# Three gates on a batch of images: six tiles' row sums on TensorE, another tail, and the spatial gates in DRAM as part, row, column

### What does this kernel compute?

```python
mean = x.mean(axis=(0, 2, 3), keepdims=True)
var = x.var(axis=(0, 2, 3), keepdims=True)
x_norm = (x - mean) * rsqrt(var + EPS) * bn_w + bn_b        # per channel
_zpool(z) = stack([z.max(axis=1), z.mean(axis=1)], axis=1)
_gate(z, w, b) = sigmoid(conv7x7(_zpool(z), w) + b)
x1 = transpose(x_norm, (0, 2, 1, 3)); o1 = transpose(_gate(x1, wH, bH) * x1, (0, 2, 1, 3))
x2 = transpose(x_norm, (0, 3, 2, 1)); o2 = transpose(_gate(x2, wW, bW) * x2, (0, 3, 2, 1))
o3 = _gate(x_norm, wS, bS) * x_norm                          # the spatial gate: one value for each pixel
return x + gamma * (o1 + o2 + o3) / 3
```

### Which lines change?

Six tiles instead of five have their row sums made by TensorE, and the ten others are all folded down to 16 pixels by GpSimd. `via_s` has the order part, row, column instead of row, part, column, so that a part's 16 rows are one stretch of 4096 bytes. In the last image each group's gates are fetched up to three steps earlier, VectorE adds 8 units instead of 6, and the products of those from step 14 on are put into the PSUM tensor `turn_ps`.

```diff
-    GROUP = (1, 4, 7, 10, 13)
+    GROUP = (1, 4, 6, 9, 11, 14)
-    GROUPED = (8, 6, 6, 6, 6)
-    COPIES = {GROUP[1] + 1: (0, 1), GROUP[3] + 1: (2, 3), GROUP[4] + 2: (4,)}
+    GROUPED = (6, 6, 4, 6, 4, 6)
+    COPIES = {GROUP[1] + 1: (0, 1), GROUP[3] + 2: (2, 3), GROUP[5] + 1: (4, 5)}
...
+    S_ROWS_LAST = {4 * g - 7 if 4 * g > 7 else 0: g for g in range(1, GROUPS) if g != GROUPS // 2}
+    S_ROWS_LAST[min(FIRST_S)] = GROUPS // 2
...
-    DVE_ADDS = range(TAIL + 1, 2 * TILES, 4)
+    DVE_ADDS = range(TAIL + 2, 2 * TILES, 3)
+    APART = max(STACK_NEW.keys() & set(range(UNITS - LEAD, TAIL + 6))) + 1
...
-        via_s = nc.dram_tensor("via_s", (H, PARTS, W), BF16, kind="Internal").ap()
+        via_s = nc.dram_tensor("via_s", (PARTS, H, W), BF16, kind="Internal").ap()
...
+        def apart(s, last):
+            return last and s in DVE_ADDS and s >= APART
+        def product_unit(s, last):
+            return turn_ps[:, :, :].rearrange("p b q -> p (b q)") if apart(s, last) else scaled_unit(s, last)
...
-                    sp.dma_start(via_s[OUT_ROWS[part], :, b * W // 2:(b + 1) * W // 2],
+                    sp.dma_start(via_s[:, OUT_ROWS[part], b * W // 2:(b + 1) * W // 2].rearrange("a r w -> r a w"),
                                   ws_parts[b * H // 2:(b + 1) * H // 2, :, C // 2:]).then_inc(s_left, 16)
...
-                rows = pix[SROW:KROWS, g % 2, :].rearrange("a (r w) -> a r w", w=W)
-                gate_s = via_s[g * GROWS:(g + 1) * GROWS].rearrange("r a w -> a r w")
-                sp.dma_start(rows, gate_s).then_inc(s_rows[g % 2], 16)
+                sp.dma_start(pix[SROW:KROWS, g % 2, :],
+                             via_s[:, g * GROWS:(g + 1) * GROWS].rearrange("a r w -> a (r w)")
+                             ).then_inc(s_rows[g % 2], 16)
...
+                    if s in S_ROWS_LAST and last:
+                        g = S_ROWS_LAST[s]
+                        sp.wait_ge(gates_ready, unit(j, 2 * g - 2, 0) if g > 1 else unit(j, 0, 0))
+                        spread_gate_s(j, g)
...
                     if not (first and i < 2):
-                        pool.wait_ge(fold_used, folds(n, i) - (i > 0))
+                        pool.wait_ge(fold_used, folds(n, i) - 1)
...
-                    if third(i):
-                        pool.wait_ge(fold2_ready, folds(n, i + 1))
-                        pool.tensor_tensor(folded2[:, b, :, :, 0:W // 8], folded2[:, b, :, :, 0:W // 8],
-                                           folded2[:, b, :, :, W // 8:W // 4], ALU.add).then_inc(fold3_ready, 1)
+                    pool.wait_ge(fold2_ready, folds(n, i + 1))
+                    pool.tensor_tensor(folded2[:, b, :, :, 0:W // 8], folded2[:, b, :, :, 0:W // 8],
+                                       folded2[:, b, :, :, W // 8:W // 4], ALU.add).then_inc(fold3_ready, 1)
...
                         dve.tensor_reduce(wsum[:, :, k * ROWS:(k + 1) * ROWS],
-                                          folded2[:, i % 2, :, :, 0:W // 8 if third(i) else W // 4], AX.X, ALU.add
+                                          folded2[:, i % 2, :, :, 0:W // 8], AX.X, ALU.add
                                           ).then_inc(fold_used, 1)
...
-                dve.tensor_tensor(unit_px, gates_ps[:, f, :], unit_px, ALU.mult).then_inc(gated, 1)
+                if apart(2 * r + f, last):
+                    dve.wait_ge(w_stacked, STACKS * (half_count(j, LOW) + 1))
+                    dve.wait_ge(dve_added, dve_adds(2 * r + f))
+                dve.tensor_tensor(product_unit(2 * r + f, last), gates_ps[:, f, :], unit_px, ALU.mult
+                                  ).then_inc(gated, 1)
...
-                        dve.tensor_tensor(image[:, r, f, :], image[:, r, f, :], scaled_unit(s, last), ALU.add
+                        dve.tensor_tensor(image[:, r, f, :], product_unit(s, last), image[:, r, f, :], ALU.add
                                           ).then_inc(dve_added, 1)
```

More of the change, by code:

```diff
@@ L57, in triple_gate_kernel @@
     IDENTS = 11
-    GROUP = (1, 4, 7, 10, 13)
+    GROUP = (1, 4, 6, 9, 11, 14)
     FOLDED = [k for k in range(TILES) if k not in GROUP]
-    GROUPED = (8, 6, 6, 6, 6)
-    COPIES = {GROUP[1] + 1: (0, 1), GROUP[3] + 1: (2, 3), GROUP[4] + 2: (4,)}
+    GROUPED = (6, 6, 4, 6, 4, 6)
+    COPIES = {GROUP[1] + 1: (0, 1), GROUP[3] + 2: (2, 3), GROUP[5] + 1: (4, 5)}
+    assert (TILES - len(GROUP)) % 2 == 0
     assert sum(GROUPED) == UNITS
@@ L140, in triple_gate_kernel @@
         folded2 = fold2.rearrange("p b (f r w) -> p b f r w", f=HALVES, w=W // 4)
-        grouped = [normed[:, 0, 1, t * C:(t + 1) * C] for t in range(4)] + [gates_sb[:, C:2 * C]]
+        grouped = [normed[:, 0, 1, t * C:(t + 1) * C] for t in range(4)] + [gates_sb[:, C:2 * C], gates_sb[:, 2 * C:3 * C]]
         h_total = normed[:, 1, 1, TPX - C:TPX]
@@ L289, in folds @@
             return n * len(FOLDED) + i
[L291 to L296, removed]
         OUT_ROWS = {UP: slice(0, H // 2), LOW: slice(H // 2, H)}
@@ L352, in spread_gate_s @@
                     sp.wait_ge(s_left, 32 * (half_count(m, g // PICKS) + 1))
-                rows = pix[SROW:KROWS, g % 2, :].rearrange("a (r w) -> a r w", w=W)
-                gate_s = via_s[g * GROWS:(g + 1) * GROWS].rearrange("r a w -> a r w")
-                sp.dma_start(rows, gate_s).then_inc(s_rows[g % 2], 16)
+                sp.dma_start(pix[SROW:KROWS, g % 2, :],
+                             via_s[:, g * GROWS:(g + 1) * GROWS].rearrange("a r w -> a (r w)")
+                             ).then_inc(s_rows[g % 2], 16)
                 skip = ROWS if g == 0 else 0
-                rows = pix[KROWS:KSAME, g % 2, skip * W:].rearrange("a (r w) -> a r w", w=W)
-                before = via_s[g * GROWS - ROWS + skip:(g + 1) * GROWS - ROWS].rearrange("r a w -> a r w")
-                sp.dma_start(rows, before).then_inc(s_rows[g % 2], 16)
+                before = via_s[:, g * GROWS - ROWS + skip:(g + 1) * GROWS - ROWS]
+                sp.dma_start(pix[KROWS:KSAME, g % 2, skip * W:], before.rearrange("a r w -> a (r w)")
+                             ).then_inc(s_rows[g % 2], 16)
             def step(j, here, after, first=False, last=False):
@@ L367, in step @@
                         pools_back(after)
-                    if s in S_ROWS and not (last and S_ROWS[s] == 0):
+                    if s in S_ROWS and not last:
                         spread_gate_s(j + 1 if S_ROWS[s] == 0 else j, S_ROWS[s])
+                    if s in S_ROWS_LAST and last:
+                        g = S_ROWS_LAST[s]
+                        sp.wait_ge(gates_ready, unit(j, 2 * g - 2, 0) if g > 1 else unit(j, 0, 0))
+                        spread_gate_s(j, g)
                     if goes(LEAVE_S, s, False, last):
@@ L602, in sweep1 @@
                         act.wait_ge(w_grouped, n * UNITS + sum(GROUPED[:last_t + 1]))
-                        to = grouped[4] if first_t == 4 else normed[:, 0, 1, first_t * C:(last_t + 1) * C]
+                        to = gates_sb[:, C:3 * C] if first_t == 4 else normed[:, 0, 1, first_t * C:(last_t + 1) * C]
                         act.activation(to, turn_ps[:, first_t // 2 % 2, 0:len(COPIES[k]) * C], ACT.Identity
@@ L692, in scale @@
                     act.wait_ge(c_summed, unit(N, 0, 0))
+                elif apart(before, last):
+                    act.wait_ge(gated, dve_units(j, before, last) + 1)
                 elif last and before in DVE_ADDS:
@@ L799, in sweep1 @@
                         i = FOLDED.index(k)
[L800 to L803, removed]
+                        dve.wait_ge(fold3_ready, folds(n, i + 1))
                         dve.tensor_reduce(wsum[:, :, k * ROWS:(k + 1) * ROWS],
-                                          folded2[:, i % 2, :, :, 0:W // 8 if third(i) else W // 4], AX.X, ALU.add
+                                          folded2[:, i % 2, :, :, 0:W // 8], AX.X, ALU.add
                                           ).then_inc(fold_used, 1)
```

### What did one profiled run look like?

The page is one execution under the profiler, slowest core; times in us unless marked ns, Lnnn a source line. Parts: engine busy times, 40 slices in busy tenths (PEclk is TensorE's granted clock), DMA queues, the critical chain, the costliest instruction groups (busy, mean ns, idle before and its releaser), DMA issues.

```text
span 2546.1 us, 56959 instructions
## 1 busy us (share of the span) xinstructions
PE 1982.2 (78%) x20344; PEld 1398.9 (55%) x20344; DVE 2421.5 (95%) x1730; ACT 1995.3 (78%) x2042; POOL 2242.0 (88%) x1304
## 2 busy tenths in 40 slices
PE   6998998998996777777777777777777777677774
PEld 6988898888884444444444444443443444334341
DVE  7999999999998999999999999999999999999996
ACT  5787787786885788888888788888878888788875
POOL 8999999999996689888898889888888898888978
PEclk9999999999997777776777677777776777767775
DMA  9999999899850599999999999999999999999985
GB/s 327 411 410 410 392 374 385 338 375 377 347 210 14 202 320 317 318 325 313 325 324 313 308 328 321 315 320 315 320 317 314 327 323 309 311 315 314 322 309 226
DMA packets 254637, 810.74 MB, mean 318 GB/s; under 512 B 48378, under 2 KB 59940, under 8 KB 254500
## 3 DMA queue, kind: packets, MB, share of 16 engines
q1 hardware_dynamic: 251096, 802.33, 89.2%
q10 hardware_dynamic: 3404, 6.30, 0.6%
HBM read 532.19 MB, written 276.34 MB: 318 GB/s over the span
## 4 chain that ended last, share of the span: by engine, by line
POOL 44%; DMA 23%; issue 18%; DVE 7%; SPq 4%; PE 2%; ACT 1%; POOLq 1%; ACTq 0%; DVEq 0%
POOL image L550 20%; DMA out<-image 17%; POOL scaled L498 12%; DMA image<-in_x 4%; POOL cmax_b L501 4%; DVE gates_ps L792 3%; POOL gates_sb L544 3%; SPq L311 1%; SPq L383 1%; DVE wmax L867 1%; DVE cmax_b L877 1%; PE conv_ps L1030 1%; DMA via_lines<-a_row_w 1%; POOL z_h L518 1%; DVE scaled L894 1%
## 5 line engine op out<-in xcount | busy, mean ns | idle before, releaser
L550 POOL TENSOR_TENSOR image<-image,scaled 128x1024 f32<-128x1024 f32 x419 | 988.4, 2366 | 185.8 <-DVE scaled L894 185.1
L644 ACT ACTIVATE normed<-image,small 128x1024 f32<-128x1024 f32 x512 | 632.1, 1236 | 200.7 <-DMA image<-in_x 151.9
L700 ACT ACTIVATE scaled<-image,small 128x1024 f32<-128x1024 f32 x496 | 612.4, 1235 | 83.1 <-POOL image L550 81.0
L867 DVE TENSOR_REDUCE wmax<-normed 128x16 f32<-128x2048 f32 x256 | 581.4, 2271 | 32.1 <-ACT normed L644 31.1
L1021 PE MATMUL csum_ps<-normed,mean_strip 128*32 128x128 f32 x8192 | 428.9, 345 | 220.4 <-ACT normed L644 201.2
L877 DVE TRANSPOSE_TENSOR_REDUCE cmax_b<-normed 128x64 f32<-128x2048 f32 x256 | 588.9, 2300 | 0.0
L792 DVE SCALAR_TENSOR_TENSOR gates_ps<-image,small,gates_ps 128x1024 f32<-128x1024 f32 x480 | 585.9, 1281 | 0.0
L597 ACT ACTIVATE pix<-image,small 128x2048 f32<-128x2048 f32 x256 | 513.6, 2006 | 45.6 <-issue 14.8
L894 DVE TENSOR_TENSOR scaled<-gates_ps,scaled 128x1024 f32<-128x1024 f32 x421 | 505.6, 1201 | 31.9 <-ACT scaled L700 28.0
L1021 PEld LDWEIGHTS csum_ps<-normed,mean_strip 128*32 128x32 f32 x8192 | 249.9, 133 | 458.9 <-ACT normed L644 366.2
L928 PE MATMUL conv_ps<-ident,image 128*128 128x128 f32 x4096 | 467.2, 274 | 9.6 <-DMA image<-in_x 9.6
(11 more groups left out here) (116 smaller groups left out, 1710.0 us busy)
## 6 DMA issues: line engine op xcount, KB each, us to landing
image<-in_x SPq DMA_DIRECT2D x256, 1024.0 KB, 9.9
out<-image SPq DMA_DIRECT2D x512, 512.0 KB, 5.3
image<-in_x SPq DMA_DIRECT2D x480, 512.0 KB, 5.0
kept_pools<-normed ACTq DMA_DIRECT2D x16, 384.0 KB, 4.4
z_h<-kept_pools SPq DMA_DIRECT2D x32, 128.0 KB, 3.6
pix<-via_s SPq DMA_DIRECT2D x240, 12.0 KB
bands<-via_lines SPq DMA_DIRECT2D x1, 2688.0 KB, 13.3
z_w<-kept_pools SPq DMA_DIRECT2D x16, 128.0 KB, 4.4
```

The costliest lines, as they stand in the source:

```text
L550: pool.tensor_tensor(image[:, r, f, :], image[:, r, f, :], product, ALU.add).then_inc(added, 1)
L644: act.activation(normed[:, k % 2, f, :], image[:, k, f, :], ACT.Identity, scale=col(A, f), bias=col(D, f)).then_inc(normed_ready, 1)
L700: act.activation(scaled_unit(s, last), image[:, r, f, :], ACT.Identity, scale=col(A3, f), bias=col(D3, f)).then_inc(scaled_ready, 1)
L867: dve.tensor_reduce(wmax[:, :, k * ROWS:(k + 1) * ROWS], normed[:, k % 2].rearrange("p f (r w) -> p f r w", w=W), AX.X, ALU.max).then_inc( ...
```

### How fast was the old version?

| | |
|---|---|
| time, median of 3 runs | 2538.56 us |
| the profiled execution, time / span | 2547.82 us / 2546.1 us |
| reading sweep with its start | 0 to about 780 us |
| gating sweep | about 840 to 2546 us |
| VectorE, ScalarE, GpSimd, TensorE, share of the span | 95%, 78%, 88%, 78% |
| 200 to 400 us: VectorE, GpSimd, TensorE busy | 195.5, 191.3, 174.2 us of 200 |
| 400 to 600 us: VectorE, GpSimd, TensorE busy; DMA share | 195.6, 192.0, 178.4 us of 200; 0.92 |
| 1400 to 2000 us: VectorE, GpSimd, TensorE busy; DMA share | 577.0, 524.8, 451.8 us of 600; 0.95 |
| 2470 to 2546 us: VectorE, GpSimd, TensorE busy | 56.4, 62.4, 38.4 us of 76 |
| DMA packets: all, under 512 bytes | 254637, 48378 |

### Did it help?

Faster: a run takes 0.99% less time than it did.

The changed kernel took 2512.05 us, the median of 4 runs (2510.07 to 2515.91), beside 2539.42 us of the kernel before (2530.41 to 2541.25). The ratio is 0.9901, with a 95% interval of 0.9875 to 0.9927: about 25 us, 1.0%, faster. The profiled execution took 2510.07 us, span 2508.3; it is shorter than the span before by 37.8 us, more than the medians say, because the profiled execution before was one of its longer ones. So lengths of stretches are compared only where they repeat from run to run.

The account below looks back on a forecast made before the run. It took GpSimd, beside VectorE, to bound the reading sweep, VectorE the gating sweep, and GpSimd's additions the tail. 2538.6 - 11 - 5 - 4 = 2518.6 us; predicted 2519 us, range 2502 to 2534.

Parts of the forecast that it names:

- all three of its terms: Gains forecast by stage: reading sweep 11 us, gating sweep 5 us, tail 4 us, all taken off 2538.6 us.
- Reading sweep, forecast 11 us: Reading sweep: GpSimd loses 0.7 us an image, period 47.0 to near 46.3 us, over 16 images about 11 us.
- GpSimd stays the bound, VectorE gets free: Reading sweep: VectorE's sums shrink 1.7 us an image, so GpSimd alone bounds it, near 46.3 us an image.
- Gating sweep, forecast 5 us: Gating sweep: fewer, longer gate-fetch pieces on a 95% busy DMA system take back 5 of VectorE's 54 us waiting, by judgement.
- The forecast's way to a slower end: Gating sweep: long gate-fetch pieces land later, 0.3 us wait at each of 128 groups, about 2569 us; slower by over 0.5%: 0.06.
- Tail, forecast 4 us: Last image: two additions leave GpSimd's gapless 13, 5.2 us less, partly eaten by VectorE's longer queue: 4 us.
- TensorE has slack for 16 more transposes an image: Reading sweep: 16 more transposes cost TensorE about 2 us, within some 5 us of slack an image.

### Why was the prediction right, and where its sizes were off?

The main cause of the measured outcome, 2539.4 to 2512.1 us, is the reading sweep, which was bound by GpSimd together with VectorE: with a sixth tile's row sums made by TensorE, GpSimd had about 0.5 us less to do for each image and no longer waited 0.6 us for VectorE, and an image took 45.9 us in place of 47.0. With that part of the change alone the kernel took 2511.4 us against 2529.2 on the same chip, 17.7 of about 25 us. The forecast of 2519 us, range 2502 to 2534, named the right bound in the two stages that paid, but missed a part of what the change does in each, and all three of its terms were mis-sized: 11, 5 and 4 us against 17.7, 1.3 and 6.3 with each part alone. That its sum of 20 came as near to 25 as it did is in part luck, as the term that was too large made up for some of the two that were too small.

- **Reading sweep, forecast 11 us, measured 16 to 18.** The forecast took 0.7 us an image off GpSimd's own work, counted from busy times; from start to start the traces give 0.5: before, an image's folds with the addition of the totals took 46.4 us without the wait (348.69 to 395.65 us, less 0.60), after, 45.9 (349.75 to 395.60). A third fold of 0.735 us busy adds 0.8 from start to start. What the forecast left out is a wait. With eleven folded tiles the first fold of an image used the same buffer as the last fold of the image before, and had to wait for VectorE's sum of it; the trace of before shows this as 6.6 us in 500, 0.6 us an image. With ten folded tiles the two buffers alternate over the image's end too, and the trace after has no wait of GpSimd. The two parts, 0.5 and 0.6 us, make the 1.1 us by which the period fell; they are read from traces, as no kernel took the wait away alone. The row with the wait stood among those read, and the wait was not put into the sum.
- **GpSimd stays the bound, VectorE gets free.** Right, and shown by another kernel: with the same six tiles but the third fold kept for every other tile, GpSimd had 3.7 us less to do an image, VectorE was busy 199.6 of 200 us and waited for nobody, and the kernel took 2499.8 us against 2529.2 before, 29.6 us less. So the third folds that the change adds for five more tiles move the bound from VectorE, at 45.2 us an image, to GpSimd, at 45.9: they cost 10.9 us of reading sweep, which the changed kernel could have had as well.
- **Gating sweep, forecast 5 us, measured 1.3 with an interval that holds zero.** The step was to take back a part of VectorE's 54 us of waiting, since fewer packets burden a DMA system that is 95% busy. With the layout alone the ratio was 0.9995 (0.9982 to 1.0007). The packets did go, 48378 to 36474 under 512 bytes, but VectorE's waits for ScalarE did not follow them: from 870 to 2420 us they are 53.4, 39.1, 37.5 and 36.9 us in four kernels with the old layout and 47.4, 42.5 and 39.4 in three with the new one. TensorE did wait for the fetches themselves, 32 to 44 us with the old layout and 33 to 50 with the new one, but VectorE waited at most 3 us behind it for products that need them. The Trainium skill, "DMA: Bandwidth & Descriptors", section "Specifications", gives 512 bytes as the least transfer for line rate; no run here shows that crossing it pays. These fetches are 12 KB each, some 3 of the 811 MB that are moved. The forecast's way to a slower end, the fewer long pieces landing later, did not come: the same interval excludes a loss of more than 0.07%.
- **Tail, forecast 4 us, measured 7.8 in the trace and 6.3 in the time of the tail alone.** That GpSimd's gapless additions set the tail was right. The forecast counted two additions less, 5.2 us, minus something for VectorE's longer queue. It named the products in PSUM for VectorE's sake only; the step that it lacked is what they do for GpSimd: beside a VectorE addition with both operands in SBUF a GpSimd addition takes 3.3 us, beside one with an operand in PSUM 2.37. With those products put back into SBUF the tail took 60.8 us against 55.3, and 63.1 before, so they carry 5.5 of the 7.8 us.
- **TensorE has slack for 16 more transposes an image.** Right: it was busy 189 of 200 us after, against 178 before, and neither VectorE nor GpSimd waited for it in the sweep. ScalarE did, 23 of 500 us, but it is not the bound: the kernel with five third folds fewer ran 0.7 us an image faster with the same TensorE work.

### What carries over to other kernels?

Where two engines bound a stage together, look for a third that can take work off both; moving some of it between the two also moves the bound, and here that gave back 10.9 of 27 us. Count the waits in a group's row into the sum as well as its busy time: here two buffers with eleven uses for each image brought a wait at every image's end, and with ten uses in the changed kernel it was gone. When VectorE and GpSimd share out additions with both operands in SBUF, count them one after the other where they overlap, not side by side; an operand in PSUM takes that away.

### What did the runs show of the hardware that was not expected?

An f32 addition of 128x1024 takes VectorE 1.22 us and GpSimd 2.35 when nothing holds it up. When both operands of VectorE's lie in SBUF and a GpSimd addition overlaps it, the two took turns in these traces: the one that started first kept its time, and the other ended late. Two starts almost at once show it. In the changed kernel VectorE was first, by 0.05 us:

```profile
2463.94 1.22 DVE L923 TENSOR_TENSOR image<-normed,image 128x1024 f32<-128x1024 f32 x1
2463.99 3.38 POOL L558 TENSOR_TENSOR image<-image,normed 128x1024 f32<-128x1024 f32 x1
```

With only the tail of the kernel before changed, GpSimd was first, by 0.03 us:

```profile
2475.41 2.35 POOL L565 TENSOR_TENSOR image<-image,normed 128x1024 f32<-128x1024 f32 x1
2475.44 3.40 DVE L933 TENSOR_TENSOR image<-normed,image 128x1024 f32<-128x1024 f32 x1
```

VectorE's addition ended 1.08 us after GpSimd's there, which is about its own length: it waited for the end and then ran. Additions of VectorE that start in the middle of one of GpSimd's take 1.8 to 3.0 us, and the GpSimd addition behind takes 3.3. One operand in PSUM ends it for both: 1.22 and 2.37 us side by side. The Trainium skill, "SBUF — State Buffer", section "SBUF: two separate sides", says that a VectorE operation with two SBUF inputs and a GpSimd operation that reads SBUF contend for one shared port pair, an exclusive lock and no split of bandwidth, which goes to the one that starts first for its whole instruction. The trace agrees: 1.22 stays 1.22 and 2.35 stays 2.35 for the first, and the second takes 3.38 or 3.40.

The stretch of the gating sweep scatters from 1619 to 1640 us between profiles, the four kernels that leave the layout as it was spanning all of it, so a gain of less than about twenty microseconds there can't be read from one pair of traces.
